# A third buffer for the attention residual, and a new order of score copies, softmax and weight staging on ScalarE in a fused attention and ternary feed-forward kernel

## The diff under test

- x2r gets a third buffer, at an address of its own from tile 4 on; loads, stores, semaphores and the reloads for the second layernorm follow a table of slots, and the loads of the input rows are issued earlier in SyncE's list.
- On ScalarE the score copies of tiles 1 and 2, the first softmax and the first copies of W' and of transposed probabilities come ahead of several absolute-value passes; the later absolute-value and ternary passes take other places among the rest.
- On GpSimd the row statistics (rstd1) of the first layernorm and the second weight loads change places with stage_load and wvo_load, and the load of the bias row comes after all of them; in the second layernorm some rstd_2 come ahead of a block sum.
- In group 1 of the feed-forward stage the rounding of the second h halves (h_round on ScalarE, h_out on VectorE) comes later among the products and silu, with clips and ternary passes 36 and 37 ahead of two of them.
- mean_sum and mean_all(0) on VectorE, mean_bcast(0) on TensorE and the order of t_store with k_trans on SyncE move by a few steps. No arithmetic changes.

```diff
@@ -77,6 +77,7 @@
 PT_AFTER = {t: t - 4 for t in range(8, 16)}
 
 N_LN2A = 6
+X2_SLOT = (0, 1, 0, 1) + 4 * (2, 0, 1)
 
 
 
@@ -84,6 +85,11 @@
 def p_slot(t):
 
     return t % 6
+
+
+def x2_slot(t):
+
+    return X2_SLOT[t], X2_SLOT[:t].count(X2_SLOT[t])
 
 
 def ln2_slot(t):
@@ -170,6 +176,9 @@
         with ExitStack() as st2:
             Sd2 = sbuf(st2, "sd2", [128, 16, 128], F16)
         Sg += [sbuf(st, "sg_b", [128, 3, 4, 128], F16)]
+    with ExitStack() as st:
+        sbuf(st, "x2r_hole", [128, 8192], U8)
+        x2r_2 = sbuf(st, "x2r2", [128, E], F32)
     kq = [sbuf(big, f"kq{i}", [128, 2048], BF16) for i in range(3)]
 
     with ExitStack() as st:
@@ -207,6 +216,7 @@
     T_r = sbuf(big, "t_ring", [128, 4096], F8)
     f8o = [sbuf(big, f"f8o{i}", [128, 2048], F8) for i in range(2)] + f8x
     dt8 = [dt_lo] + dt_hi
+    x2r += [x2r_2]
 
     def unit(n, k=1):
         return wt[:, 2048 * n:2048 * (n + k)]
@@ -293,8 +303,8 @@
     d_wk = [sem(f"d_wk{i}") for i in range(8)]
     d_wvo, d_bias, d_bo = sem("d_wvo"), sem("d_bias"), sem("d_bo")
     d_x = [sem(f"d_x{i}") for i in range(12)]
-    d_xr = [sem(f"d_xr{i}") for i in range(2)]
-    d_x2s = [sem(f"d_x2s{i}") for i in range(2)]
+    d_xr = [sem(f"d_xr{i}") for i in range(3)]
+    d_x2s = [sem(f"d_x2s{i}") for i in range(3)]
     d_st = [sem(f"d_st{i}") for i in range(3)]
     d_xd = [sem(f"d_xd{i}") for i in range(3)]
     d_f8 = [sem(f"d_f8{i}") for i in range(4)]
@@ -400,10 +410,13 @@
                     e.wait_ge(g_xn, 6)
                 elif n == 0:
                     e.wait_ge(p_c, 1)
-                    e.memset(brow[:], 0.0).then_inc(g_brow, 1)
-                    e.wait_ge(g_brow, 1)
-                    e.dma_start(out=brow[0:1, :], in_=bo_d[:, :]).then_inc(d_bo, 16)
                 e.dma_start(out=stg[n % 3][:], in_=ffn_d[w][j]).then_inc(d_st[n % 3], 16)
+
+            def brow_load():
+                e.wait_ge(p_c, 1)
+                e.memset(brow[:], 0.0).then_inc(g_brow, 1)
+                e.wait_ge(g_brow, 1)
+                e.dma_start(out=brow[0:1, :], in_=bo_d[:, :]).then_inc(d_bo, 16)
 
             def clip(i):
                 n = PASS_NO["B", i]
@@ -483,30 +496,30 @@
             rstd1(1)
             ln1_xn(1)
             rstd1(3)
-            stage_load(0)
-            stage_load(1)
             ln1_xn(3)
             rstd1(5)
+            stage_load(0)
             ln1_xn(5)
+            stage_load(1)
             rstd1(7)
             ln1_xn(7)
+            rstd1(9)
             wvo_load(0)
-            rstd1(9)
+            ln1_xn(9)
             wvo_load(1)
-            ln1_xn(9)
+            rstd1(11)
             wvo_load(2)
-            rstd1(11)
             ln1_xn(11)
             stage_load(2)
+            rstd1(13)
             wvo_load(3)
             wvo_load(4)
-            rstd1(13)
-            wvo_load(5)
-            wvo_load(6)
             rstd1(15)
             ln1_xn(13)
             ln1_xn(15)
-            wvo_load(7)
+            for i in range(5, 8):
+                wvo_load(i)
+            brow_load()
             for i in range(3, 35):
                 stage_load(i)
             clip(0)
...
@@ -739,8 +751,8 @@
                 else:
                     e.wait_ge(d_kt[5], 32)
                     e.wait_ge(d_kt[7], 32)
-                    for i in range(2):
-                        e.wait_ge(d_x2s[i], 16 * 8)
+                    for i in range(3):
+                        e.wait_ge(d_x2s[i], 16 * X2_SLOT.count(i))
                 e.dma_start(out=x2l[c % 2][:], in_=scr_x2[c * 128:(c + 1) * 128, :]
                             ).then_inc(d_x2l[c % 2], 16)
 
@@ -753,30 +765,34 @@
                             ).then_inc(d_y[c % 2], 16)
 
             def x2_store(t):
+                i = x2_slot(t)[0]
                 e.wait_ge(v_x2, t + 1)
-                e.dma_start(out=scr_x2[t * 128:(t + 1) * 128, :], in_=x2r[t % 2][:]
-                            ).then_inc(d_x2s[t % 2], 16)
+                e.dma_start(out=scr_x2[t * 128:(t + 1) * 128, :], in_=x2r[i][:]
+                            ).then_inc(d_x2s[i], 16)
 
             def xr_load(t):
-                if t >= 2:
-                    e.wait_ge(d_x2s[t % 2], 16 * (t // 2))
+                i, use = x2_slot(t)
+                if use:
+                    e.wait_ge(d_x2s[i], 16 * use)
+                elif t == 4:
+                    e.wait_ge(p_pa, PSA["q", 3, 3] + 1)
                 elif t == 0:
                     e.wait_ge(p_c, 1)
                 else:
                     e.wait_ge(p_pa, PSA["v", 15, 0] + 1)
-                e.dma_start(out=x2r[t % 2][:], in_=x_d[t * 128:(t + 1) * 128, :]
-                            ).then_inc(d_xr[t % 2], 16)
+                e.dma_start(out=x2r[i][:], in_=x_d[t * 128:(t + 1) * 128, :]
+                            ).then_inc(d_xr[i], 16)
 
             def xd_load(t):
                 i = ln2_slot(t)[0]
-                e.wait_ge(d_x2s[t % 2], 16 * (t // 2 + 1))
+                e.wait_ge(d_x2s[x2_slot(t)[0]], 16 * (x2_slot(t)[1] + 1))
                 if t < N_LN2A + 1:
                     if t >= 1:
                         e.wait_ge(a_cen, t)
                     else:
                         e.wait_ge(p_av, 3)
                 elif t < N_LN2A + 3:
-                    e.wait_ge(d_x2s[i - 1], 16 * 8)
+                    e.wait_ge(d_x2s[i - 1], 16 * X2_SLOT.count(i - 1))
                 else:
                     e.wait_ge(a_cen, t - 2)
                 e.dma_start(out=xd[i][:], in_=scr_x2[t * 128:(t + 1) * 128, :]).then_inc(d_xd[i], 16)
@@ -817,35 +833,35 @@
             x2_store(3)
             xr_load(4)
             xr_load(5)
+            xr_load(6)
             xd_load(2)
             x2_store(4)
             x2_store(5)
+            xr_load(7)
             xd_load(3)
-            xr_load(6)
+            xr_load(8)
             xd_load(4)
-            xr_load(7)
             x2_store(6)
-            xr_load(8)
+            xr_load(9)
             x2_store(7)
+            xr_load(10)
             x2_store(8)
-            xr_load(9)
-            xr_load(10)
             xd_load(5)
+            xr_load(11)
             x2_store(9)
+            xr_load(12)
             gu_load(0)
-            xr_load(11)
             xd_load(6)
             x2_store(10)
+            xr_load(13)
             x2_store(11)
-            xr_load(12)
-            xr_load(13)
+            xr_load(14)
             x2_store(12)
-            xr_load(14)
+            xr_load(15)
             x2_store(13)
             gu_load(1)
             gu_load(2)
             x2_store(14)
-            xr_load(15)
             xd_load(7)
             x2_store(15)
             xd_load(8)
...
@@ -1835,156 +1850,158 @@
             abs_pass(2)
             scores(0, 0)
             scores(0, 1)
+            scores(1, 0)
+            scores(1, 1)
+            scores(2, 0)
             abs_pass(3)
-            scores(1, 0)
+            scores(2, 1)
             abs_pass(4)
-            scores(1, 1)
+            wprime(0)
+            softmax(0)
+            wprime(1)
             abs_pass(5)
+            scores(3, 0)
             abs_pass(6)
-            scores(2, 0)
-            scores(2, 1)
+            scores(3, 1)
+            pt_out(0, 0)
             abs_pass(7)
-            softmax(0)
-            wprime(0)
+            wprime(2)
             abs_pass(8)
-            wprime(1)
+            qprime(1, 0)
+            softmax(1)
+            wprime(3)
             abs_pass(9)
-            scores(3, 0)
-            pt_out(0, 0)
-            abs_pass(10)
-            scores(3, 1)
-            abs_pass(11)
-            wprime(2)
-            softmax(1)
-            abs_pass(12)
-            qprime(1, 0)
-            wprime(3)
-            abs_pass(13)
             row_biases(2)
             pt_out(0, 1)
-            abs_pass(14)
             wprime(4)
+            abs_pass(10)
             wprime(5)
-            abs_pass(15)
-            abs_pass(16)
+            abs_pass(11)
+            row_biases(3)
+            wprime(6)
             softmax(2)
-            row_biases(3)
-            abs_pass(17)
-            wprime(6)
+            abs_pass(12)
             pt_out(1, 0)
             wprime(7)
-            abs_pass(18)
...
@@ -2151,21 +2168,21 @@
             silu(1, 0, 1)
             h_round(0, 0, 1)
             silu(1, 0, 2)
+            silu(1, 0, 3)
             h_round(0, 1, 1)
-            silu(1, 0, 3)
+            silu(1, 1, 0)
+            ternary_pass(36)
+            silu(1, 1, 1)
             h_round(0, 2, 1)
-            silu(1, 1, 0)
-            h_round(0, 3, 1)
-            silu(1, 1, 1)
-            ternary_pass(36)
-            silu(1, 1, 2)
             ternary_store(36)
             stage_load(87)
+            silu(1, 1, 2)
+            ternary_pass(37)
             silu(1, 1, 3)
-            ternary_pass(37)
-            silu(1, 2, 0)
+            h_round(0, 3, 1)
             ternary_store(37)
```

(167 more changed lines are left out.)

## The computation

```python
# x: (8, 2048, 1024) float32; weights 1024x1024 (attention), 4096x1024 (feed-forward)
def layernorm(x):
    return (x - mean(x)) / sqrt(var(x) + 1e-5)

def attention(z):                               # z = layernorm(x)
    q, k, v = z @ Wq.T + bq, z @ Wk.T + bk, z @ Wv.T + bv
    scores = q @ k.T / sqrt(1024)
    top, idx = top_k(scores, 32)                # 32 largest of each row of 2048
    attn = softmax(full(-inf).at[idx].set(top))
    return (attn @ v) @ Wo.T + bo

def weight_quant(w):                            # ternary
    s = 1 / mean(abs(w)); return clip(round(w * s), -1, 1) / s
def act_quant(x):                               # 8 bits, a scale per row
    s = 127 / max(abs(x), axis=-1); return clip(round(x * s), -128, 127) / s
def bitlinear(x, w):
    return act_quant(x) @ weight_quant(w).T

def ffn(z):
    return bitlinear(silu(bitlinear(z, w_gate)) * bitlinear(z, w_up), w_down)

x = x + attention(layernorm(x))
x = x + ffn(layernorm(x))
```

## Where the time went without the edit

| | before |
|---|---|
| time, median of 3 runs (lowest to highest) | 1130.58 us (1129.33 to 1137.32) |
| the profiled execution's own time; its span | 1123.16 us; 1121.6 us |
| spans of the 8 cores | 1107.1 to 1121.6 us |
| TensorE matmuls, busy | 1063.7 us (95%) |
| VectorE, ScalarE, GpSimd, busy | 740.3 (66%), 615.3 (55%), 376.6 us (34%) |
| HBM read, written | 201.41 MB, 37.75 MB |

### Profiler output for the unedited kernel

One profiled execution on the slowest core, in us unless ns is written; L12 is line 12 of the kernel. 1 busy time (PEld: TensorE's weight loads), 2 busy tenths in 40 slices (PEclk: granted clock), 3 DMA queues, 4 the chain that ended last, 5 costly groups with the idle time before them and its releaser, 6 DMA issues.

```text
span 1121.6 us, 17307 instructions; the slowest of 8 cores (1107.1 to 1121.6 us)
## 1 busy us (share of the span) xinstructions
PE 1063.7 (95%) x5436; PEld 496.4 (44%) x5480; DVE 740.3 (66%) x1045; ACT 615.3 (55%) x655; POOL 376.6 (34%) x307
## 2 busy tenths in 40 slices
PE   5897999999999899999899899999999999999998
PEld 2453444444444345444344334444444444444443
DVE  3648937799957798556768757641665865667642
ACT  1475999767668568846667434531545424455300
POOL 0460111456563410064757746709910000000000
PEclk9898999999999999999999999999999999999999
DMA  9999887778788768879859999886755386540743
GB/s 285 325 233 271 267 287 258 242 257 272 256 321 285 237 212 285 271 227 323 265 180 279 226 296 316 271 224 141 213 155 158 87 188 209 148 132 10 168 124 113
DMA packets 131081, 252.84 MB, mean 225 GB/s; under 512 B 74544, under 2 KB 74544, under 8 KB 118704
## 3 DMA queue, kind: packets, MB, share of 16 engines
q1 hardware_dynamic: 109680, 131.10, 40.5%
q0 software_dynamic: 13968, 82.89, 23.6%
q10 hardware_dynamic: 7344, 37.75, 10.8%
HBM read 201.41 MB, written 37.75 MB: 213 GB/s over the span
## 4 chain that ended last, share of the span: by engine, by line
PE 63%; DVE 10%; issue 9%; DMA 9%; SPq 3%; POOL 3%; ACT 1%; DVEq 0%; ACTq 0%; POOLq 0%
PE psC L1184 9%; PE psA L1184 9%; PE psC L1119 7%; PE psA L1265 6%; PE psC L1265 6%; PE psA L1056 5%; PE psA L1139 3%; PE psA L1151 3%; SPq L683 3%; PE psA L1174 2%; PE psC L1174 2%; PE psA L1029 2%; PE psA L1067 2%; DMA scr_w<-wt 2%; DVE fh L2308 2%
## 5 line engine op out<-in xcount | busy, mean ns | idle before, releaser
L1151 PE MATMUL psA<-wt,qx 128*128 128x512 fp8e4 x512 | 124.0, 386 | 10.0 <-DVE h L2425 10.0
L1139 PE MATMUL psA<-wt,qx 128*128 128x512 fp8e4 x512 | 123.0, 384 | 7.2 <-DMA wt<-scr_tu 4.8
L1056 PE MATMUL psA<-xn_fm,qx 128*128 128x512 bf16 x501 | 113.5, 383 | 11.0 <-ACT S_sb L1644 7.3
L1651 ACT ACTIVATE stg<-stg 128x2048 f32<-128x2048 f32 x48 | 91.5, 1907 | 10.8 <-DMA stg<-wg_r 10.8
L449 POOL TENSOR_TENSOR wt<-wt 128x1024 fp8e4<-128x1024 fp8e4 (+1 forms) x28 | 68.5, 2462 | 76.0 <-DMA scr_w<-wt 39.2
L413 POOL TENSOR_SCALAR stg<-stg,wm,wnm 128x2048 f32<-128x2048 f32 x36 | 75.4, 2096 | 29.6 <-DMA stg<-wd_r 10.6
L2425 DVE SCALAR_TENSOR_TENSOR h<-psA,sclu,sg 128x512 f32<-128x512 f32 x64 | 47.9, 748 | 56.1 <-PE psA L1151 32.8
L1151 PEld LDWEIGHTS psA<-wt,qx 128*128 128x128 bf16 x512 | 50.3, 99 | 74.5 <-issue 17.9
L1056 PEld LDWEIGHTS psA<-xn_fm,qx 128*128 128x128 bf16 x512 | 49.7, 98 | 69.9 <-issue 13.1
L1139 PEld LDWEIGHTS psA<-wt,qx 128*128 128x128 bf16 x512 | 49.7, 99 | 67.5 <-issue 11.3
L1740 ACT ACTIVATE sg<-psA,sclg 128x512 f32<-128x512 f32 x64 | 43.3, 681 | 65.0 <-PE psA L1139 59.6
(11 more groups left out here) (209 smaller groups left out, 1977.9 us busy)
## 6 DMA issues: line engine op xcount, KB each, us to landing
stg<-wg_r POOLq DMA_DIRECT2D x32, 1024.0 KB, 7.7
stg<-wu_r POOLq DMA_DIRECT2D x32, 1024.0 KB, 6.7
stg<-wd_r ACTq DMA_DIRECT2D x29, 1024.0 KB, 10.8
wt<-scr_tg SPq DMA_DIRECT2D x32, 512.0 KB, 6.6
wt<-scr_w SPq DMA_DIRECT2D x32, 512.0 KB, 4.1
xs<-x SPq DMA_DIRECT2D x16, 512.0 KB, 16.3
x2r<-x SPq DMA_DIRECT2D x16, 512.0 KB, 6.3
scr_x<-x2r SPq DMA_DIRECT2D x16, 512.0 KB, 6.5
```

Source lines behind the costliest of these rows:

```text
L1056: mm = e.matmul(ps[:, kk * 512:(kk + 1) * 512], qx[:, t, jc, :], xn_fm[:, jc, ks:ks + 512], start=(jc == 0), stop=(jc == NE - 1))
L1139: mm = e.matmul(psA[cc % 2][:, 0:512], qx[:, c, ic, :], gt[i][:, ic * 512:(ic + 1) * 512], start=(ic == 0), stop=(ic == NE - 1))
L1151: mm = e.matmul(psA[cc % 2][:, 512:1024], qx[:, c, ic, :], ut[i][:, ic * 512:(ic + 1) * 512], start=(ic == 0), stop=(ic == NE - 1))
L1651: e.activation(out=stg[n % 3][:], in_=stg[n % 3][:], func=AF.Abs, bias=0.0, scale=1.0, accum_out=acc[:, i:i + 1]).then_inc(a_ps, 1)
```

## Measured

New time over old: 1.0162, so slower.

The change makes the kernel slower, by 1.6%. Timed against each other on one chip the kernel before takes 1133.23 us and the changed one 1151.47 us (medians); the ratio is 1.0162, with a 95% interval of 1.0089 to 1.0235. The profiled execution of the changed kernel took 1154.97 us, its slowest core 1153.4 us. The profiled execution of the kernel before (1123.16 us) was quicker than its four timed ones (1129.33 to 1137.32 us), so the two profiles lie further apart, 25.2 us in the mean span of the cores, than the two medians, 18.2 us.

What follows compares the result with a forecast made beforehand. TensorE was taken as the bound, its matmuls busy for 1063.7 of 1121.6 us. Three waits worth 8.5, 3.5 and up to 5.5 us gave at most 17.5 us; 60% surviving, about 10.5 us, gave 1120 us, range 1110 to 1130 us.

Steps and rivals of the forecast that it cites:

- The rounded halves move behind the products: Feed-forward stage: TensorE waited 4.16 us for a product, its next eight matmuls took 3.54 instead of 1.9 us; up to 5.5 us.
- The scores of the second tile wait for their copy on ScalarE: Attention: score copies move ahead of an absolute-value pass; TensorE's 7.31 us wait and slow matmuls after it, some 8.5 us.
- 60% of the sum: Share of the at most 17.5 us from the three waits that was taken to survive, about 10.5 us.
- A third buffer lets the input rows be loaded earlier: Attention times V: TensorE waited 5.3 us for x2r, 3.6 us in one piece; earlier input loads save 3.5 us.
- The way to the other side: Feed-forward stage waits longer for ternary weights delayed by later absolute-value passes: 1136 us; slower by over 1% had chance 0.05.

## Review

### Why the prediction was wrong

It was wrong in direction. It had 1120 us, and the kernel went from 1133.2 to 1151.5 us, a ratio of 1.0162 (1.0089 to 1.0235).

**The main cause.** The second halves of the rounded activations of group 0 are transposed by DMAs from SyncE's queue, and the change puts these transposes among bulk copies: two pairs stand behind loads of gate and up weights of 1 MB each, and the later rounding lets the others meet the reloads of down weights on ScalarE's queue. There the transposes are issued slowly: the longest pair took 21.5 us in the changed kernel, and 35.1 us with only SyncE's order changed, where the kernel before has 2.7 to 3.5 us for each of the last four pairs, and SyncE, which works through its list in order, holds back the next gate and up loads for that long. TensorE then waits for up-weights: 19.4 us on the mean of the cores against 2.8 us before, 33.7 us on the slowest. This part made alone on the kernel before gives a ratio of 1.0212 (1.0155 to 1.0268), SyncE's order alone 1.0213, the later rounding with its clips and ternary passes alone 1.0176 (1.0078 to 1.0274); with the part taken out of the changed kernel, groups 0 and 1 of the feed-forward stage, 273.4 us before, went from 289.9 back to 277.3 us; and with the last four transposes turned into plain copies in the same places the ratio fell from 1.0212 to 1.0085 (1.002 to 1.015). Of the 25.2 us by which the mean span of the profiles grew, 16.5 us lie in groups 0 and 1, and 6.8 us ahead of the first gate product; of these, ScalarE's new order in attention is worth 3.4 us, made alone as well as put back. Taking the part out of the changed kernel left the ratio at 1.0107 (1.0058 to 1.0156), an interval that overlaps with the change's own; in time alone this is not clear.

The Trainium skill has in "DMA: Bandwidth & Descriptors", section "Queues, rings and completion order": on each DMA engine, descriptors are consumed in ring order. The traces agree that what is queued ahead matters: behind two loads issued within 11 us a pair took 20.3 us (the changed kernel with the reloads of down weights held back) and 35.1 us (SyncE's order alone). The order alone does not explain it, for plain copies in that place took 1.6 to 5.9 us a pair. The same page of the Trainium skill says in "Issuing engines are not separate DMA queues" that the sequencer's time to start a DMA is usually small relative to the DMA itself; here it was not, 35.1 us for two, and the measurement decides.

**Step by step.**

- *"The rounded halves move behind the products, which is worth up to 5.5 us."* This step failed, and in sign. It priced the wait of 4.16 us for the product on VectorE and did not ask when SyncE could then issue the transposes and what stood behind them in its list. The wait for the product did shrink (10.0 to 5.1 us over the span on the slowest cores, 8.7 to 7.5 us on the mean of the cores), but the part as a whole costs 18.5 us of groups 0 and 1 when made alone (291.9 against 273.4 us).
- *The scores of the second tile wait for their copy on ScalarE; with the copy moved ahead, 8.5 us are at stake.* The step itself was right, even small: the 7.3 us wait went, and the first product with V came 10.5 us earlier. What failed was to let 60% of the sum survive without following ScalarE's list further. Its later copies stand behind ternary passes and row statistics that wait for weight transfers, so TensorE met new waits of 7.3 us for qx and 4.0 us for PT_r, and at the first gate product the kernel was 6.8 us behind. With this order alone on the kernel before the ratio is 1.0065 (1.0011 to 1.0119): it gives nothing, and costs a little.
- *A third buffer lets the input rows be loaded earlier, which saves 3.5 of the 5.3 us that TensorE waits for x2r.* This step failed. The wait of VectorE that the buffer aims at did go: VectorE stood 4.3 us for a load of input rows on the slowest core before, and on that same core after the change it did not stand for one at all. But TensorE's wait for x2r there went from 5.3 to 6.7 us. On every core TensorE's wait for x2r was longer after the change (7.1 against 3.2 us on the mean). The buffer alone was not run; with the moved halves but ScalarE's old order, the kernel had a ratio of 1.0213 with the buffer and GpSimd's new order and 1.0212 without them.
- *The way to the other side: later absolute-value passes make the weights late, 1136 us.* Late weights came, but in the main by another road, through the issue of transposes: with ScalarE's new order alone the waits for gate and up weights were 5.8 us, with the moved halves alone 22.4 us. It was given 5% together with every other slow outcome, and its size was short by 15 us.

**The spread between the cores.** How long a pair is held differs from core to core (9.7 to 35.1 us for the last one with SyncE's order alone), and the time of the kernel is that of the slowest core. With SyncE's order alone the slowest core lay 19.2 to 22.3 us above the mean of the cores in each of three executions, against 4.1 to 10.2 us in ten of the kernel before on the same chip. For the changed kernel a wider spread is not shown: 6.8 to 18.2 us in its four executions, and up to 16.5 us for the kernel before on another chip.

**What stays open.** With the moved halves taken out, the changed kernel is still at 1.0107 (1.0058 to 1.0156), and ScalarE's order alone makes 1.0065 (1.0011 to 1.0119); the intervals overlap, so whether the third buffer or GpSimd's new order costs anything beside ScalarE's new order is not settled. Beside its old order they cost nothing that shows. By what mechanism a transpose is held up is open too, and so is how much has to be on its way: the runs show only that it takes the transposes, and not their place alone, and that one load ahead of a pair, with nothing beside it, is not enough (4.6 to 5.9 us behind load 10 in the kernel before).

### What to carry to other kernels

Before moving work so that one engine waits less, follow what it feeds on every in-order list behind it: here a wait of TensorE of 4 us was traded for pairs of transposes that held the queue of the weight loads for up to 21.5 us. Keep DMA transposes ahead of bulk copies on their queue, and out of the time of bulk copies on the others. To let the next two loads pass first does not help: with SyncE's order alone loads 11 and 12 were ahead, load 13 was held instead, and the kernel took 2.1% more. An early gain on TensorE lasts only as long as the copying engine's list is not paced by something else; look for that pace (here weight transfers) before counting the gain.

### What the runs showed of the hardware that was not expected

- A transpose of a 128x1024 bf16 block takes SyncE about 1.3 us to issue when little is queued, and up to 25.4 us when it stands behind gate and up loads (24.8 us on the slowest core); it is not a fixed cost of the instruction. The group row of the sixteen transposes with SyncE's order alone, slowest core (least, median and most in ns), against medians of 1.3 to 1.4 us over the cores:

```profile
L683 SPq DMA_TRANSPOSE k_fm<-kq x16: 1216/1425/24817, 600.5 to 653.9; - x16
```

- Copies of the same bytes in the same place, without the transpose, took 1.2 to 5.9 us a pair over the eight cores of the kernel whose last four transposes are plain copies.
- The two ways to bring transposes among bulk copies do not add: 1.0213 with SyncE's order alone, 1.0176 with the later rounding alone, 1.0212 with both.
